# Weights laid out on the host, four buffers of w2, and W_ih loaded last in a four-layer conditioned recurrence

## The chip, the cores and the metric

The kernel runs on one core of a Trainium2 chip. The metric is the device time of one execution in microseconds (us), as a median of runs; less is better. One execution was also recorded by the hardware profiler, and every row below is from that record of the kernel before.

## The reference

The input x is 2 x 2048 x 512 in float32, and cond is 2 x 512. Four layers follow one another, each added to its own input:

```
ae     = layernorm(cond) * ln_g + ln_b                 # 2 x 512
hid    = gelu(ae @ w1 + b1)                            # 2 x 512
xw     = hid @ w2 + b2                                 # w2 is 512 x 8192
xa, xb = two halves of xw, each (2, 512, RANK=8)       # the rank is the fastest index
layer  = base + einsum('bdr,bkr->bdk', xa, xb)         # one 512 x 512 matrix for each of the 2 sequences
x0 = 2*x + x @ layer
x1 = x0 + tanh(x0 @ W_ih.T + cond @ W_hh.T + b_ih + b_hh)
x2 = x1 + lstm(x1; Wx2, Wh2, b2), y = x2 + lstm(x2; Wx3, Wh3, b3)   # 2048 steps each, start state cond
```

## The kernel before

The program has two blocks, and all engines meet at the end of the first before any goes on. The first is `condition()` (L123), which makes `layer`, the transposed `W_ih` and the term of cond in the tanh. The second is `layers_and_recurrence()` (L695). It first takes x through the first two layers in tiles of 256 tokens (L518, L531, with turns of the rows of x at L484 between them), and beside that GpSimd (POOL) cuts Wh2 and Wh3 into three bfloat16 parts each (L577 to L583). Then Wx2 is loaded, and the two recurrences run, one step of each in turn, 2048 steps each, in a loop written out over 40 chunks of 16 steps.

In `condition()` w2 comes in eight pieces of 1024 columns, 2 MB each, on SyncE's (SP's) DMA queue, into three buffers (`NW2 = 3`). The order of the pieces is `ORDER`, the half that makes xb first. The reference has the rank as the fastest index of a column, and the matmuls want all columns of one rank side by side. So `put_by_rank` (L198) copies each piece into one more buffer, `ranked`, which stands in rank order: ScalarE (ACT) copies the first half of it and VectorE (DVE) the second. There is one `ranked`, so copy k waits for product k-1 (`s_xw`). `product(k)` (L393) is 80 small matmuls of TensorE (PE), and it waits for both halves. A buffer of w2 comes free when both copies out of it are done (L309 to L311).

W_hh and W_ih are loaded in row order on GpSimd's queue (L334, L337) and turned on chip: 16 transposes of TensorE each (L381), and four copies out of PSUM by ScalarE (L366, L370). TensorE's order is product 0, turn of W_hh, product 1, turn of W_ih, product 2, the term of cond (L443 to L447), product 3, the turn of the first tile of x (L450). After that products 4 to 7 each make a slice of xa: VectorE masks it (L287), two matmuls multiply it with xb into two rows of `layer` (L460), and VectorE adds `base` (L296).

Of the kernel before, what the change touches and what calls it, by code (L numbers as in the profile page):

```python
# [32 lines left out]
P = 128  # L33
NB = 2
T = 2048
D = 512
# [28 lines left out]
def block_cols(ap, h):  # L65

    return ap[:, P * h:P * h + P]
# [55 lines left out]
def condition(nc, ins, keep, turn):  # L123
    ident, cond_t, layer, wih_t, hterm = keep["ident"], keep["cond_t"], keep["layer"], keep["wih_t"], keep["hterm"]
    W2N = 1024
    NPIECE = 2 * D * RANK // W2N
    NW2 = 3

# [5 lines left out]
    with ExitStack() as ctx:  # L134
# [22 lines left out]
        biases_t = m.sb("biases_t", [P, 2 * NH])  # L157
        wih = m.sb("wih", [P, NH, D])
        whh = m.sb("whh", [P, NH, D])
        whh_t = m.sb("whh_t", [P, NH, D])  # L160
        base = m.sb("base", [P, NH, D])
        w2 = [m.sb(f"w2_{i}", [P, NH, W2N]) for i in range(NW2)]

        ranked = m.sb("ranked", [P, NH, RANK, ND])

# [12 lines left out]
        s_w1, s_b1 = m.sem("c_w1"), m.sem("c_b1")  # L178
        s_whh, s_wih = m.sem("c_whh"), m.sem("c_wih")
        s_bias = m.sem("c_bias")  # L180
        s_base = m.sem("c_base")
        s_w2 = [m.sem(f"c_w2_{i}") for i in range(NW2)]
        s_b2 = m.sem("c_b2")
        s_ranked = [m.sem(f"c_ranked{i}") for i in range(2)]
        s_zero, s_ident, s_select = m.sem("c_zero"), m.sem("c_ident"), m.sem("c_select")
        s_dve = m.sem("c_dve")
        s_sqrt, s_gelu = m.sem("c_sqrt"), m.sem("c_gelu")
        s_whh_t, s_wih_t = m.sem("c_whh_t"), m.sem("c_wih_t")
        s_cond_t, s_ae_t, s_hid_r, s_hid_t = (m.sem(f"c_{n}") for n in ("cond_t", "ae_t", "hid_r", "hid_t"))
        s_turn, s_term_r, s_term_t = m.sem("c_turn"), m.sem("c_term_r"), m.sem("c_term_t")  # L190
        s_b1_t, s_bias_t, s_b2_r = m.sem("c_b1_t"), m.sem("c_bias_t"), m.sem("c_b2_r")
# [4 lines left out]
        V = {}  # L196

        def put_by_rank(copy, eng, k, half):  # L198

            hs = slice(NH // 2 * half, NH // 2 * half + NH // 2)  # L200
            eng.wait_ge(s_w2[k % NW2], (k // NW2 + 1) * DMA)
            if k:
                eng.wait_ge(s_xw, k)
            copy(ranked[:, hs, :, :], w2[k % NW2][:, hs, :].rearrange("p h (d r) -> p h r d", r=RANK)
                 ).then_inc(s_ranked[half], 1)

# [3 lines left out]
        with nc.Block() as block:  # L210
            @block.vector
            def _(dve):
# [47 lines left out]
                def second(k):  # L260
                    put_by_rank(dve.tensor_copy, dve, k, 1)
                    dve.wait_ge(s_xw, k + 1)
                    done(dve.tensor_copy(xb[:, of_piece(ORDER[k])], factor[k % 2][:, 0:ND]), f"xb{k}")
# [17 lines left out]
                for k in range(HALF, NPIECE):  # L281
                    n = ORDER[k]
                    if k == HALF:
                        put_by_rank(dve.tensor_copy, dve, k, 1)
                    dve.wait_ge(s_xw, k + 1)
                    for b in range(NB):
                        step = dve.tensor_scalar(xa[:, b, of_piece(n)], factor[k % 2][:, 0:ND], mask[:, b:b + 1],  # L287
                                                 None, ALU.mult)
                        step.then_inc(s_factor, 1)
                    if k + 1 < NPIECE:  # L290
                        put_by_rank(dve.tensor_copy, dve, k + 1, 1)
                    if k == HALF:
                        dve.wait_ge(s_base, DMA)
                    for b in range(NB):
                        dve.wait_ge(s_layer, NB * n + b + 1)
                        dve.tensor_tensor(layer[b][:, n, :], bank[(NB * n + b) % 4][:, :], base[:, n, :],  # L296
                                          ALU.add).then_inc(s_made, 1)

            @block.sync
            def _(sp):  # L300
                sp.dma_start(cond[:, :], ins["cond"]).then_inc(s_cond, DMA)
                load_blocked(sp, w1[:, :, :], ins["w1"], s_w1)
                for dst, src in ((ln_g, ins["ln_g"]), (ln_b, ins["ln_b"])):
                    for b in range(NB):
                        sp.dma_start(dst[b:b + 1, :], src.rearrange("(o d) -> o d", o=1)).then_inc(s_ln, DMA)
                sp.dma_start(b1[:, :], ins["b1"].rearrange("(h p) -> h p", p=P)).then_inc(s_b1, DMA)
                sp.dma_start(b2_row[:, :], ins["b2"].rearrange("(n i) -> n i", i=W2N)).then_inc(s_b2, DMA)
                for k, n in enumerate(ORDER):
                    if k >= NW2:  # L309
                        for half in range(2):  # L310
                            sp.wait_ge(s_ranked[half], k - NW2 + 1)  # L311
                    load_blocked(sp, w2[k % NW2][:, :, :], ins["w2"][:, W2N * n:W2N * n + W2N], s_w2[k % NW2])
                    if k == 1:
                        turn.load_rows(sp, 0)
                sp.wait_ge(turn.s_turn, NH)
                turn.load_rows(sp, 1)

            @block.gpsimd
            def _(pool):
# [13 lines left out]
                pool.wait_ge(s_w1, DMA)  # L333
                pool.dma_start(whh[:, :, :], ins["W_hh"].rearrange("(a p) i -> p a i", p=P)).then_inc(s_whh, DMA)  # L334
                pool.wait_ge(s_b2, DMA)
                pool.tensor_copy(b2[0:NPIECE, :, :], b2_row[:, :].rearrange("n (d r) -> n r d", r=RANK)).then_inc(s_b2_r, 1)
                pool.dma_start(wih[:, :, :], ins["W_ih"].rearrange("(a p) i -> p a i", p=P)).then_inc(s_wih, DMA)  # L337
                first = 0
# [11 lines left out]
            def _(act):  # L350
# [9 lines left out]
                for h in range(NH):  # L360
                    act.activation(hid_p[:, 0, h, 0:NB], small[:, P + C * h:P + C * h + NB], ACT.Gelu,
                                   bias=b1_t[:, h:h + 1]).then_inc(s_gelu, 1)
                put_by_rank(act.copy, act, 0, 0)
                for k in range(4):
                    act.wait_ge(s_turn, k + 1)
                    act.copy(whh_t[:, k, :], bank[k][:, :]).then_inc(s_whh_t, 1)  # L366
                put_by_rank(act.copy, act, 1, 0)
                for k in range(4):
                    act.wait_ge(s_turn, 4 + k + 1)
                    act.copy(wih_t[:, k, :], bank[k][:, :]).then_inc(s_wih_t, 1)  # L370
                put_by_rank(act.copy, act, 2, 0)
                put_by_rank(act.copy, act, 3, 0)
                turn.copy(act, 0, bank)
                for k in range(HALF, NPIECE):
                    put_by_rank(act.copy, act, k, 0)

            @block.tensor
            def _(pe):
                def turned(rows, k):
                    for a in range(4):  # L380
                        mm = pe.transpose(bank[k][:, P * a:P * a + P], block_cols(rows[:, a, :], k), ident[:, :])  # L381
                    mm.then_inc(s_turn, 1)

                def rows_by_tile(out, columns, moving):
# [8 lines left out]
                def product(k):  # L393
                    n = ORDER[k]
                    for half in range(2):
                        pe.wait_ge(s_ranked[half], k + 1)
                    if 2 <= k < HALF + 2:
# [4 lines left out]
                    for i in range(NI):  # L402
                        for h in range(1 + NH):
                            for j in range(NJ):
                                columns = hid_p[:, i, h - 1, :] if h else select[:, n, i, :]
                                moving = (ranked[:, h - 1] if h else b2)[:, NJ * i + j, :]
                                mm = pe.matmul(to[C * j:C * j + C, :], columns, moving,
# [24 lines left out]
                pe.wait_ge(s_dve, V["hid_p"])  # L432
                product(0)
                pe.wait_ge(s_whh, DMA)
                for k in range(4):
                    turned(whh, k)
                product(1)
                pe.wait_ge(s_wih, DMA)
                for k in range(4):
                    pe.wait_ge(s_whh_t, k + 1)  # L440
                    turned(wih, k)
                product(2)
                rows_by_tile(by_row[:, P:2 * P], cond_p, whh_t).then_inc(s_term_r, 1)  # L443
# [4 lines left out]
                product(3)  # L448
                pe.wait_ge(s_wih_t, 4)
                turn.transpose(pe, 0, bank)  # L450
# [50 lines left out]
class ResidualLayers:  # L501
# [3 lines left out]
    def __init__(self, m, keep, turn):  # L505
        self.layer, self.wih_t, self.hterm, self.turn = keep["layer"], keep["wih_t"], keep["hterm"], turn
        self.s_l0, self.s_l1, self.s_tanh, self.s_x0, self.s_x1, self.s_store = (
            m.sem(f"p_{n}") for n in ("l0", "l1", "tanh", "x0", "x1", "store"))
# [17 lines left out]

    def second(self, pe, u, ho, to):
        if ho == 0:
            pe.wait_ge(self.s_x0, NH * u + NH)
# [628 lines left out]
def build(nc, ins, out):  # L1158
    x1_dram = nc.dram_tensor("x1_t_all", [P, NH, NB, T], F32, kind="Internal").ap()
    with ExitStack() as ctx:  # L1160
# [10 lines left out]
        keep["layer"] = [area[b].rearrange("p (h d) -> p h d", h=NH) for b in range(NB)]  # L1171
        keep["area"] = area
        keep["wih_t"] = area[2].rearrange("p (h d) -> p h d", h=NH)

# [33 lines left out]


# [15 lines left out]
```

## Time and profile before

| | |
|---|---|
| time before, median of 3 runs | 11880.57 us (11880.24 to 11880.81) |
| the profiled execution's own time | 11879.89 us |
| its span, first to last instruction | 11878.0 us |
| TensorE busy | 11821.8 us, 100% of the span |
| first block, `condition()` | 0 to 83.08 us |
| first two layers, six tiles | 83.12 to 259.15 us |
| the first instruction of the recurrence's projections | 262.49 us |

The span is the time from the first to the last instruction on any engine; the time of the run is 1.9 us longer. A busy TensorE is not one at its peak, since matmuls overlap one another in the record. The granted clock of TensorE is a share of full speed: 1.00 is 2.4 GHz, 0.50 is 1.2 GHz.

### The profile page before, as it was taken

How to read it: one execution, taken by the hardware profiler on the slowest of the kernel's cores; microseconds unless marked ns; L12 is line 12 of the kernel's file. 1: busy time of each engine (PE TensorE's matmuls, PEld its weight loads, DVE VectorE, ACT ScalarE, POOL GpSimd, SP SyncE). 2: the span in 40 equal slices, each digit the busy share in tenths (PEclk: the TensorE clock that was granted, in tenths of full speed). 3: DMA queues.
4: the chain of work that ended last, by engine and by line, in shares of the span. 5: the costliest groups of instructions: out<-in, count | busy, mean ns of one | idle time of the engine just before them, and what ended most of it. 6: DMA issues, size and time to landing. Idle time of an engine off the chain costs nothing.

```text
span 11878.0 us, 432877 instructions
## 1 busy us (share of the span) xinstructions
PE 11821.8 (100%) x232412; PEld 2720.0 (23%) x100764; DVE 8287.9 (70%) x46342; ACT 3254.8 (27%) x20602; POOL 1422.2 (12%) x5238
## 2 busy tenths in 40 slices
PE   8999999999999999999999999999999999999999
PEld 5222222222222222222222222222222222222222
DVE  2677777777777777777777777777777777777776
ACT  2222222222222222222222222222222222222222
POOL 4011111111111111111111111111111111111110
PEclk9999999999999999999999999999999999999999
DMA  4000000000000000000000000000000000000000
GB/s 165 25 4 5 4 5 4 5 5 4 5 5 4 5 5 4 4 5 5 4 5 5 4 5 5 4 5 5 5 4 5 5 4 5 5 4 5 5 5 4
DMA packets 374516, 107.65 MB, mean 9 GB/s; under 512 B 349594, under 2 KB 357830, under 8 KB 372436
## 3 DMA queue, kind: packets, MB, share of 16 engines
q1 hardware_dynamic: 362372, 61.96, 2.8%
q8 instruction: 1314, 21.53, 0.8%
q0 software_dynamic: 3504, 11.56, 0.3%
q14 instruction: 766, 6.28, 0.2%
q10 hardware_dynamic: 6560, 6.32, 0.2%
HBM read 62.98 MB, written 16.78 MB: 7 GB/s over the span
## 4 chain that ended last, share of the span: by engine, by line
PE 99%; DVE 0%; issue 0%; ACT 0%; POOL 0%; POOLq 0%
PE bank L80 89%; PE bank L888 7%; PE bank L518 1%; PE bank L531 1%; PE bank L898 0%; PE bank L484 0%; DVE gates_t L1080 0%; DVE wx L544 0%; DVE gates_t L1091 0%; DVE turned L1048 0%; DVE state L1117 0%; DVE state L1114 0%; ACT gate_o L970 0%; DVE state L1110 0%; DVE pre L1086 0%
## 5 line engine op out<-in xcount | busy, mean ns | idle before, releaser
L80 PE MATMUL bank<-wh,state 128*6 128x512 bf16 x197472 | 11056.3, 378 | 8.1 <-DVE state L1117 8.1
L1079 DVE STREAM_TRANSPOSE gates_t<-bank 128x256 f32<-128x256 f32 x4096 | 1844.0, 450 | 2199.2 <-PE bank L80 2197.7
L80 PEld LDWEIGHTS bank<-wh,state 128*6 128x6 bf16 x65824 | 1590.9, 86 | 7374.6 <-issue 6491.0
L965 ACT ACTIVATE gate_if<-pre 128x16 f32<-128x16 f32 x4096 | 899.1, 220 | 7258.1 <-DVE pre L1084 7258.1
L1110 DVE TENSOR_TENSOR state<-gate_o,tanh_c 128x8 f32<-128x8 f32 x4096 | 688.8, 168 | 851.9 <-ACT tanh_c L972 817.0
L1091 DVE STREAM_TRANSPOSE gates_t<-bank 128x128 f32<-128x128 f32 x4096 | 1253.1, 306 | 0.0
L1080 DVE STREAM_TRANSPOSE gates_t<-bank 128x128 f32<-128x128 f32 x4096 | 1123.1, 274 | 0.0
L970 ACT ACTIVATE gate_o<-pre 128x8 f32<-128x8 f32 x4096 | 861.6, 210 | 950.1 <-DVE pre L1097 950.1
L1003 POOL TENSOR_TENSOR y<-x,state 128x8 f32<-128x8 f32 x2048 | 435.3, 213 | 5349.1 <-DVE state L1117 5349.0
L1003 POOL TENSOR_TENSOR x<-x1r,state 128x8 f32<-128x8 f32 x2048 | 435.6, 213 | 4958.9 <-DVE state L1117 4958.9
L972 ACT ACTIVATE tanh_c<-g_c 128x8 f32<-128x8 f32 x4096 | 859.9, 210 | 10.8 <-DVE g_c L1101 10.8
L968 ACT ACTIVATE g_fc<-pre 128x8 f32<-128x8 f32 x4096 | 855.3, 209 | 0.0
L888 PE MATMUL bank<-wx,x1p 128*32 128x128 f32 x16384 | 800.2, 273 | 1.5 <-DVE turned L1048 1.5
L888 PEld LDWEIGHTS bank<-wx,x1p 128*32 128x32 f32 x16384 | 493.6, 110 | 1311.3 <-issue 981.2
L1101 DVE TENSOR_TENSOR_SCAN g_c<-gate_if,g_fc 128x16 f32<-128x16 f32 x4096 | 785.5, 192 | 11.5 <-issue 11.5
L1117 DVE TENSOR_TENSOR state<-state 128x8 f32<-128x8 f32 x4096 | 691.6, 169 | 139.7
L1114 DVE TENSOR_TENSOR state<-state 128x8 f32<-128x8 f32 x4096 | 690.8, 169 | 139.9
L1086 DVE TENSOR_REDUCE pre<-gates_t 128x8 f32<-128x32 f32 x4096 | 763.7, 186 | 0.0
L1097 DVE TENSOR_REDUCE pre<-gates_t 128x8 f32<-128x32 f32 x4096 | 763.2, 186 | 0.0
L1084 DVE TENSOR_REDUCE pre<-gates_t 128x16 f32<-128x64 f32 x4096 | 732.5, 179 | 1.4 <-issue 0.7
L1094 DVE TENSOR_TENSOR g_fc<-gate_if,g_c 128x8 f32<-128x8 f32 x4096 | 689.8, 168 | 0.0
L888 PE MATMUL bank<-wx,x 128*32 128x128 f32 x16384 | 536.3, 273 | 3.7 <-DVE turned L1048 3.7
(123 smaller groups left out, 2952.9 us busy)
## 6 DMA issues: line engine op xcount, KB each, us to landing
w<-in_w SPq DMA_DIRECT2D x8, 2048.0 KB, 13.5
out<-y_rows SPq DMA_DIRECT2D x1020, 8.0 KB, 1.8
wx<-in_x SPq DMA_DIRECT2D x16, 512.0 KB, 5.2
x1p<-x_t_all SPq DMA_DIRECT2D x128, 64.0 KB, 2.7
x1r<-x_t_all SPq DMA_DIRECT2D x128, 64.0 KB, 2.6
x_t_all<-wx ACTq DMA_DIRECT2D x6, 1024.0 KB, 4.8
wx<-in_Wh POOLq DMA_DIRECT2D x8, 512.0 KB, 4.1
wx<-in_Wh POOLq DMA_DIRECT2D x16, 256.0 KB, 4.6
```

What stands on the lines that cost most here:

```text
L80: return pe.add_instruction(mybir.InstMatmult(name=nc.get_next_instruction_name(), engine=mybir.EngineType.PE, ins=[pe.lower_ap(moving), p ...
L888: mm = pe.matmul(proj[l][q % 2][C * j:C * j + C, 0:QN], tokens, w[:, j, QM * q:QM * q + QM, :], start=(h == 0), stop=(h == NH - 1), tile_p ...
L965: act.activation(gate_if[l][:, :, :, 1], pre[l][:, 0:2 * HB].rearrange("p (w n) -> p w n", w=2), ACT.Sigmoid).then_inc(S[l]["if"], 1)
L968: act.activation(g_fc[l][:, :, 0], pre[l][:, 2 * HB:3 * HB], ACT.Tanh).then_inc(S[l]["g"], 1)
L970: act.activation(gate_o[l][:, :], pre[l][:, 3 * HB:], ACT.Sigmoid)
L972: act.activation(tanh_c[l][:, :], g_c[l][:, :, 1], ACT.Tanh).then_inc(S[l]["tanh"], 1)
L1003: pool.tensor_tensor(dst[:, :, :, i:i + 1], src[:, :, :, i:i + 1], part(state[l], 0).rearrange("p h (b o) -> p h b o", o=1), ALU.add).then ...
L1079: dve.transpose(gates_t[l][:, 0:gf, NS * NB:], banked[:, 0:gf]).then_inc(s["trans_if"], 1)
L1080: dve.transpose(gates_t[l][:, gf:ifg, NS * NB:], banked[:, gf:ifg]).then_inc(s["trans_g"], 1)
L1086: dve.tensor_reduce(sums[:, gf:ifg], terms[:, gf:ifg], AXX, ALU.add).then_inc(s["pre_g"], 1)
L1091: dve.transpose(gates_t[l][:, ifg:, NS * NB:], apart).then_inc(s["trans_o"], 1)
L1101: dve.tensor_tensor_scan(g_c[l][:, :, :].rearrange("p n two -> p (n two)"), gate_if[l][:, 0, :, :].rearrange("p n two -> p (n two)"), g_fc ...
```

## The change

The host lays four arrays out otherwise before the kernel is built. W_ih and W_hh are handed over transposed. The columns of w2, and the elements of its bias b2, are put in rank order inside each piece of 1024. Then a piece of w2 arrives as the matmuls read it: `put_by_rank`, `ranked` and their semaphores go, and `product(k)` reads the buffer of w2 itself and waits for its load. A buffer comes free after its product, and there are four. The 32 transposes of W_hh and W_ih and the eight copies out of PSUM go. W_hh is loaded on GpSimd's queue at the place it had; W_ih is loaded on SyncE's queue behind the last piece of w2, and the first matmul that reads it, in the second block, waits for it.

```
-    NW2 = 3
+    NW2 = 4
...
-        wih = m.sb("wih", [P, NH, D])
-        whh = m.sb("whh", [P, NH, D])
-        w2 = [m.sb(f"w2_{i}", [P, NH, W2N]) for i in range(NW2)]
-        ranked = m.sb("ranked", [P, NH, RANK, ND])
+        w2 = [m.sb(f"w2_{i}", [P, NH, RANK, ND]) for i in range(NW2)]
...
                 def second(k):
-                    put_by_rank(dve.tensor_copy, dve, k, 1)
...
-                    if k + 1 < NPIECE:
-                        put_by_rank(dve.tensor_copy, dve, k + 1, 1)
...
                     if k >= NW2:
-                        for half in range(2):
-                            sp.wait_ge(s_ranked[half], k - NW2 + 1)
-                    load_blocked(sp, w2[k % NW2][:, :, :], ins["w2"][:, W2N * n:W2N * n + W2N], s_w2[k % NW2])
+                        sp.wait_ge(s_xw, k - NW2 + 1)
+                    load_blocked(sp, w2[k % NW2][:, :, :, :].rearrange("p h r d -> p h (r d)"),
+                                 ins["w2"][:, W2N * n:W2N * n + W2N], s_w2[k % NW2])
                     if k == 1:
                         turn.load_rows(sp, 0)
+                load_blocked(sp, wih_t[:, :, :], ins["W_ih"], keep["s_wih"])
                 sp.wait_ge(turn.s_turn, NH)
                 turn.load_rows(sp, 1)
...
-                pool.dma_start(whh[:, :, :], ins["W_hh"].rearrange("(a p) i -> p a i", p=P)).then_inc(s_whh, DMA)
+                load_blocked(pool, whh_t[:, :, :], ins["W_hh"], s_whh)
                 pool.wait_ge(s_b2, DMA)
-                pool.tensor_copy(b2[0:NPIECE, :, :], b2_row[:, :].rearrange("n (d r) -> n r d", r=RANK)).then_inc(s_b2_r, 1)
-                pool.dma_start(wih[:, :, :], ins["W_ih"].rearrange("(a p) i -> p a i", p=P)).then_inc(s_wih, DMA)
+                pool.tensor_copy(b2[0:NPIECE, :, :], b2_row[:, :].rearrange("n (r d) -> n r d", r=RANK)).then_inc(s_b2_r, 1)
...
-                put_by_rank(act.copy, act, 0, 0)
-                for k in range(4):
-                    act.wait_ge(s_turn, k + 1)
-                    act.copy(whh_t[:, k, :], bank[k][:, :]).then_inc(s_whh_t, 1)
-                put_by_rank(act.copy, act, 1, 0)
-                for k in range(4):
-                    act.wait_ge(s_turn, 4 + k + 1)
-                    act.copy(wih_t[:, k, :], bank[k][:, :]).then_inc(s_wih_t, 1)
-                put_by_rank(act.copy, act, 2, 0)
-                put_by_rank(act.copy, act, 3, 0)
                 turn.copy(act, 0, bank)
-                for k in range(HALF, NPIECE):
-                    put_by_rank(act.copy, act, k, 0)
...
                 def product(k):
                     n = ORDER[k]
-                    for half in range(2):
-                        pe.wait_ge(s_ranked[half], k + 1)
+                    pe.wait_ge(s_w2[k % NW2], (k // NW2 + 1) * DMA)
...
                 product(0)
+                product(1)
+                product(2)
                 pe.wait_ge(s_whh, DMA)
-                for k in range(4):
-                    turned(whh, k)
-                product(1)
-                pe.wait_ge(s_wih, DMA)
-                for k in range(4):
-                    pe.wait_ge(s_whh_t, k + 1)
-                    turned(wih, k)
-                product(2)
                 rows_by_tile(by_row[:, P:2 * P], cond_p, whh_t).then_inc(s_term_r, 1)
...
     def second(self, pe, u, ho, to):
+        if u == 0 and ho == 0:
+            pe.wait_ge(self.s_wih, DMA)
...
+def laid_out(short, a):
+    if short in ("W_ih", "W_hh"):
+        return a.T
+    if short in ("w2", "b2"):
+        by_rank = a.reshape(a.shape[:-1] + (NH * 2, P, RANK))
+        return by_rank.swapaxes(-1, -2).reshape(a.shape)
+    return a
...
-        a = np.ascontiguousarray(inputs[name])
+        a = np.ascontiguousarray(laid_out(short, np.asarray(inputs[name])))
```

## Rows read from the trace of the kernel before

**Rows 1.** Chain that ended last, in order of time: start us, us, what.

```profile
83.12 14.05 PE bank L518 x64
...
262.49 2.83 PE bank L888 x96
```

**Rows 2.** Windows of two stages: busy us by engine, granted clock, DMA share, GB/s.

```profile
0.00:83.08 83.08, 45.21 (x780) 35.85 (x780) 32.14 (x56) 40.81 (x29) 14.57 (x28) 0.94 0.73 280
...
262.40:11878.00 11615.60, 11598.70 (x230896) 2562.91 (x99248) 8222.29 (x46225) 3182.17 (x20501) 1296.29 (x5120) 1.00 0.03 5
```

**Rows 3.** Timeline of TensorE, 0 to 100 us; in brackets idle before, and releaser.

```profile
38.89 0.55 PE L407 MATMUL cfactor<-b,select 128*32 128x128 f32 x8 [4.61 <-ACT ranked L204]
...
42.77 1.06 PE L388 MATMUL cby_row<-whh_t,cond_p 128*32 128x128 f32 x32
...
44.42 0.33 PE L447 MATMUL csmall<-ident,rows 128*128 128x128 f32 x1
47.05 0.43 PE L407 MATMUL cfactor<-b,select 128*32 128x128 f32 x8 [2.30 <-ACT ranked L204]
...
49.37 1.97 PE L484 MATMUL cbank<-ident,wx 128*128 128x128 f32 x16
...
64.23 0.42 PE L407 MATMUL cfactor<-b,select 128*32 128x128 f32 x8 [1.65 <-ACT ranked L204]
...
67.10 1.98 PE L460 MATMUL cbank<-xb,xa 128*128 128x512 f32 x4 [0.47 <-DVE xa L287]
70.73 0.43 PE L407 MATMUL cfactor<-b,select 128*32 128x128 f32 x8 [1.65 <-ACT ranked L204]
...
77.21 0.43 PE L407 MATMUL cfactor<-b,select 128*32 128x128 f32 x8 [1.64 <-ACT ranked L204]
```

**Rows 4.** Timeline of VectorE and then ScalarE, 0 to 100 us.

```profile
13.20 0.17 DVE L258 COPY hid_p<-hid_p 128x8 f32<-128x8 f32 x1 [1.22 <-ACT hid_p L361]
...
66.69 0.61 DVE L287 TENSOR_SCALAR xa<-cfactor,mask 128x128 f32<-128x128 f32 x2 [2.75 <-PE cfactor L407]
...
82.10 0.69 DVE L296 TENSOR_TENSOR area<-cbank,base 128x512 f32<-128x512 f32 x1 [0.17 <-PE cbank L460]
...
50.06 2.05 ACT L490 COPY wx<-cbank 128x512 f32<-128x512 f32 x4 [3.07 <-PE cbank L484]
...
66.75 3.93 ACT L204 COPY ranked<-w 128x2048 f32<-128x2048 f32 x1 [2.56 <-PE cfactor L407]
```

**Rows 5.** Timeline of SyncE's queue, issues of pieces 2, 5, 7, and of Wx2.

```profile
6.23 3.49 SPq L103 DMA_DIRECT2D w<-in_w  x1
...
38.87 0.37 SPq L103 DMA_DIRECT2D w<-in_w  x1
...
55.90 0.37 SPq L103 DMA_DIRECT2D w<-in_w  x1
...
217.06 2.04 SPq L103 DMA_DIRECT2D wx<-in_Wx  x3
```

**Rows 6.** DMA issues at 6.2, 10, 38, 55, 217 us: KB, us to landing.

```profile
w<-in_w SPq DMA_DIRECT2D x1, 2048.0 KB, 28.1
...
wih<-in_W_ih POOLq DMA_DIRECT2D x1, 1024.0 KB, 12.7
...
w<-in_w SPq DMA_DIRECT2D x1, 2048.0 KB, 10.8
...
w<-in_w SPq DMA_DIRECT2D x1, 2048.0 KB, 8.7
...
wx<-in_Wx SPq DMA_DIRECT2D x2, 1024.0 KB, 14.0
```

**Rows 7.** Windows inside `condition()`, columns as in rows 2.

```profile
26.00:46.00 20.00, 11.39 (x210) 10.29 (x210) 4.37 (x7) 11.04 (x7) 0.00 (x0) 0.83 1.03 407
...
40.00:42.00 2.00, 2.00 (x47) 2.00 (x43) 0.00 (x0) 0.00 (x0) 0.00 (x0) 0.50 1.01 403
```

**Rows 8.** Timeline of GpSimd, its first instruction of the second block.

```profile
83.08 1.01 POOL L1189 MEMSET bias_all<- 128x512 f32 x2 [65.42 <-POOLq L210]
```

More of the change, by code:

```diff
@@ L178, in condition @@
         s_w1, s_b1 = m.sem("c_w1"), m.sem("c_b1")
-        s_whh, s_wih = m.sem("c_whh"), m.sem("c_wih")
+        s_whh = m.sem("c_whh")
         s_bias = m.sem("c_bias")
@@ L183, in condition @@
         s_b2 = m.sem("c_b2")
-        s_ranked = [m.sem(f"c_ranked{i}") for i in range(2)]
         s_zero, s_ident, s_select = m.sem("c_zero"), m.sem("c_ident"), m.sem("c_select")
@@ L187, in condition @@
         s_sqrt, s_gelu = m.sem("c_sqrt"), m.sem("c_gelu")
-        s_whh_t, s_wih_t = m.sem("c_whh_t"), m.sem("c_wih_t")
         s_cond_t, s_ae_t, s_hid_r, s_hid_t = (m.sem(f"c_{n}") for n in ("cond_t", "ae_t", "hid_r", "hid_t"))
-        s_turn, s_term_r, s_term_t = m.sem("c_turn"), m.sem("c_term_r"), m.sem("c_term_t")
+        s_term_r, s_term_t = m.sem("c_term_r"), m.sem("c_term_t")
         s_b1_t, s_bias_t, s_b2_r = m.sem("c_b1_t"), m.sem("c_bias_t"), m.sem("c_b2_r")
@@ L196, in condition @@
         V = {}
[L198 to L205, printed above, removed]
         def of_piece(n):
@@ L282, in _ @@
                     n = ORDER[k]
-                    if k == HALF:
-                        put_by_rank(dve.tensor_copy, dve, k, 1)
                     dve.wait_ge(s_xw, k + 1)
@@ L362, in _ @@
                                    bias=b1_t[:, h:h + 1]).then_inc(s_gelu, 1)
-                put_by_rank(act.copy, act, 0, 0)
-                for k in range(4):
-                    act.wait_ge(s_turn, k + 1)
-                    act.copy(whh_t[:, k, :], bank[k][:, :]).then_inc(s_whh_t, 1)
-                put_by_rank(act.copy, act, 1, 0)
-                for k in range(4):
-                    act.wait_ge(s_turn, 4 + k + 1)
-                    act.copy(wih_t[:, k, :], bank[k][:, :]).then_inc(s_wih_t, 1)
-                put_by_rank(act.copy, act, 2, 0)
-                put_by_rank(act.copy, act, 3, 0)
                 turn.copy(act, 0, bank)
-                for k in range(HALF, NPIECE):
-                    put_by_rank(act.copy, act, k, 0)
             @block.tensor
             def _(pe):
[L379 to L382, printed above, removed]
                 def rows_by_tile(out, columns, moving):
@@ L405, in product @@
                                 columns = hid_p[:, i, h - 1, :] if h else select[:, n, i, :]
-                                moving = (ranked[:, h - 1] if h else b2)[:, NJ * i + j, :]
+                                moving = (w2[k % NW2][:, h - 1] if h else b2)[:, NJ * i + j, :]
                                 mm = pe.matmul(to[C * j:C * j + C, :], columns, moving,
@@ L448, in _ @@
                 product(3)
-                pe.wait_ge(s_wih_t, 4)
                 turn.transpose(pe, 0, bank)
@@ L506, in __init__ @@
         self.layer, self.wih_t, self.hterm, self.turn = keep["layer"], keep["wih_t"], keep["hterm"], turn
+        self.s_wih = keep["s_wih"]
         self.s_l0, self.s_l1, self.s_tanh, self.s_x0, self.s_x1, self.s_store = (
@@ L1172, in build @@
         keep["area"] = area
+        keep["s_wih"] = m.sem("p_wih")
         keep["wih_t"] = area[2].rearrange("p (h d) -> p h d", h=NH)
```

## The prediction

> **What bounds the kernel now.** I read the windows of the stages first. The recurrence holds 11615.6 of the 11878.0 us of span with TensorE busy throughout, and the change touches no instruction of it [rows 2]. All that is touched lies in the first 83.08 us, where TensorE is busy for only 45.21. Then the chain of waits: its pieces from 83.12 us on are TensorE's own [rows 1], and GpSimd's first work of the second block also starts at 83.08, after 65.42 us idle at the block's end [rows 8]. So the two blocks meet at a barrier, and the second starts when the last add of `condition()` is done (82.10 + 0.69 = 82.79; 83.08 for the barrier) [rows 4]. The question is how far that barrier moves to the left.
>
> The timeline of TensorE shows what holds it there. In the last pieces a product starts every 6.49 us (64.23, 70.73, 77.21), each released by ScalarE's copy into `ranked` [rows 3]. That copy takes 3.93 us and starts when the product before is done (66.75) [rows 4]. So ScalarE's copy and the product take turns on one buffer. Earlier pieces wait for the same copy, and for the buffers to come free: three of w2, each held until its copies are done.
>
> Last the transfers, since four buffers are useless if the queue is full already. From 26 to 46 us the DMA engines are at 407 GB/s with a busy share of 1.03: they are full [rows 7]. Piece 2 is issued at 6.23 and lands 28.1 later, at 34.3; piece 5 is issued at 38.87 and lands at 49.7 [rows 5, 6]. That is 15.4 us for three pieces, 5.1 each, with the queue never empty. Only then does the kernel fall behind its transfers: piece 7 is issued at 55.90, when its buffer comes free, and lands at 64.6 [rows 5, 6]. So the copies are the bound of the second half only; in the first half the loads are.
>
> **Part by part.** *Copies gone.* A period of the second half becomes TensorE's own: from the start of a product at 64.23 to that of its two layer matmuls at 67.10, and 1.98 more [rows 3]: 4.85 us in place of 6.49. The 0.47 us in it, in which VectorE makes xa (0.61) [rows 4], stays. VectorE's half of the copy was behind ScalarE's and is worth nothing more.
>
> *Four buffers.* When product 3 is done (about 40 us, below), pieces 4 to 6 are still open, some 13 us of data at 5.1 each. So the queue stays full to the last piece.
>
> *W_ih out of the way.* Its 1 MB is issued between 10 and 11 us and lands 12.7 later, so ahead of piece 2 [rows 6]. Half a piece is 2.6 us. Behind the last piece, it delays none: piece 2 lands at 31.7, piece 4 at 42.0, piece 7 at 34.3 - 2.6 + 5 x 5.1 = 57.2.
>
> *TensorE up to there.* Product 2 starts when piece 2 lands, after a long idle, as the product at 38.89 did; from that start to the end of the last transpose of the term was 44.42 + 0.33 - 38.89 = 5.9 us, slow product included [rows 3]. So 37.6. Product 3 (here already: 36.8) takes 2.3 as from 47.05 to 49.37: 39.9. The turn of x and its copies take 50.06 + 2.05 - 49.37 = 2.7 [rows 3, 4]: 42.6, and piece 4 is there. Three periods of 4.85 bring product 7 to 57.2. Data and engine come to the same time; two arrivals so close rarely cost nothing, and I add 0.2: 57.4.
>
> *The tail* from the start of the last product to the barrier is unchanged: 83.08 - 77.21 = 5.87 [rows 3, 8]. The barrier falls at 63.3, 19.8 us earlier.
>
> *The turns of W_hh and W_ih*, 32 transposes and eight copies, are worth nothing by themselves: they lie in waits for loads. W_hh needs only to land before product 2 ends. *The bias b2* is copied by GpSimd in the same place, now unit-strided; product 0 waits for `hid_p`, done at 13.37 [rows 4].
>
> *W_ih last* is costed at nothing: it lands half a piece after piece 7, at 59.8, and the first matmul that reads it comes 14.05 us of L518 and a turn after the barrier, near 79 [rows 1]. The cover is 19 us; without it the loss is one for one, since TensorE's whole stream stands behind that wait. SyncE issues the next rows of x behind it (they move past a load of half a piece, landing near 62.5), wanted at 77.
>
> *Behind the barrier* all moves together. The one thing that could stay is Wx2: issued at 217.06, landed 14.0 later at 231.1, wanted at 262.49 [rows 1, 5, 6]. Even unmoved it would be there before 242.7.
>
> **Bounds.** Low: if the queue ran at 407 GB/s from 2 us on and the landing had no lag, the 21 MB up to piece 7 (eight pieces, and w1, x, W_hh, base at 1 MB each) would take 51.5 us: 53.5, barrier 59.4, a gain of 23.7. High: if moving W_ih spares nothing, piece 7 lands at 49.7 + 2 x 5.1 = 59.9, barrier 65.8, a gain of 17.3. I take 19.8, since landings were 5.1 us apart over three pieces.
>
> The Trainium skill, DMA: Bandwidth & Descriptors (Specifications), gives about 358 GB/s as a core's share of HBM. By it, the estimate for those 21 MB would be 58.6 us, a barrier near 66.5. The rows show 407 over 20 us, so the measurement decides.
>
> **The rivals.** *A: the transfers are no bound.* Counting engines alone: product 0 at 13.4, slow for 3.9, two products of 2.3, the term 2.0 (42.77 to 44.75), product 3 2.3, the turn 2.7, three periods of 4.85 and the tail: barrier at 49.4, a gain of 33.7, time 11846.2. The full DMA engines [rows 7] speak against it: 21 MB can't be there by 43.5 us.
>
> *B: TensorE falls to half clock between pieces.* After 4.61 us idle the product at 38.89 took 3.9 us, with a granted clock of 0.50 beside it (1.2 GHz); after 2.30 us idle the next took 2.3 [rows 3, 7]. Copies gone means TensorE waits for DMA. My sum has that for product 2. Where product 7 and its two matmuls were also slow, 1.6 + 2.0 us come on top: 11863.7. Against it: from product 3 on TensorE is idle for under 1 us per piece. The Trainium skill, TensorE: Matmul & The Clock Gate (HAM oscillation), tells of a kernel whose every burst behind a DMA wait began slow; that would be this rival.
>
> *C: the last piece shares the engines with what is behind it.* W_ih and two blocks of x rows, 2 MB, are issued while piece 7 is under way; if they are served beside it and not after it, it lands up to one piece later: 62.3, barrier 68.4, time 11865.2. For it: piece 7 took 8.7 us from issue to landing with x behind it [rows 6], 3.6 more than its data. Against it: pieces queued together landed 5.1 us apart, not at once. The Trainium skill, DMA: Bandwidth & Descriptors (Queues, rings and completion order), says that descriptors are consumed in ring order but completion is not first in, first out; the landings here look ordered.
>
> *D: slower.* The recurrence's code is unchanged, but its place in the instruction stream and its semaphore numbers move. It makes 4,096 steps of a layer in 11615.6 us [rows 2]; 4.8 ns on each, 0.17% of one, eat the gain, and 10.6 ns make it slower by over 0.2%. Nothing in the trace gives such a cost, but it is the only stage long enough.
>
> **The numbers.** Made against the profiled execution, 11879.9 - 19.8 = 11860.1; its own time is 0.7 under the median, so I say 11860.4. Chances: the forecast 0.68 (its own range 11856.8 to 11863), A 0.06, B 0.10, C 0.12, D 0.04. 11857 to 11867 holds the forecast, B and C but for their edges, some 0.86. A change of 0.2% is 23.8 us, about what a measurement of this kernel tells from no change; the forecast is 0.17%. Over it lie A and the forecast's edge: faster 0.08; slower D: 0.04; the same 0.88.
>
> **What would show it.** The barrier at 63 us; piece 7 landing near 57; products 4 to 7 spaced 4.9 to 5.2 us and released by the load of w2; DMA full until 57; no ScalarE instruction between the turn of x and the barrier; the first matmul of L531 not waiting for W_ih; the stretch from barrier to end within 1 us of 11794.9. A wrong rate of the loads would make the prediction wrong first, then a change in the recurrence.

## The result, and the profile after

The changed kernel takes 11859.23 us (median of 19 runs, 11857.98 to 11861.79) against 11882.36 us for the kernel before (19 runs, 11879.41 to 11889.36). The ratio is 0.998, with an interval from 0.9974 to 0.9987: faster by 0.2%, or 15 to 31 us. The forecast was 11860.4 us, 19.8 us less. The medians are 23.1 us apart, but the runs of the kernel before spread over 10 us. By the two profiled executions it is 20.5 us: 11878.0 against 11857.5 us of span.

The chain in order of time shows where the second block starts, which stood at 83.12 [rows 1]:

```profile
63.51 14.05 PE bank L474 x64
...
242.88 2.83 PE bank L846 x96
```

19.61 us of the 20.5 are there already at the first row. At the second, the first projection of the recurrence, it is again 19.61 (262.49 before): the two layers take as long as before. The last 0.9 us come out of the recurrence, which no line of the change touches; the builds below differ there by more than that.

TensorE's timeline in `condition()`; L369 is the product, L439 the turn of x, L415 the layer matmuls, and brackets hold the idle time before and what ended it:

```profile
31.94 0.66 PE L369 MATMUL cfactor<-b,select 128*32 128x128 f32 x8 [6.52 <-DMA w<-in_w]
...
38.00 0.43 PE L369 MATMUL cfactor<-b,select 128*32 128x128 f32 x8
...
40.33 1.97 PE L439 MATMUL cbank<-ident,wx 128*128 128x128 f32 x16
43.17 0.43 PE L369 MATMUL cfactor<-b,select 128*32 128x128 f32 x8 [0.88 <-ACT wx L445]
...
48.01 0.43 PE L369 MATMUL cfactor<-b,select 128*32 128x128 f32 x8
...
52.79 0.43 PE L369 MATMUL cfactor<-b,select 128*32 128x128 f32 x8
...
57.61 0.43 PE L369 MATMUL cfactor<-b,select 128*32 128x128 f32 x8
...
60.47 1.98 PE L415 MATMUL cbank<-xb,xa 128*128 128x512 f32 x4 [0.47 <-DVE xa L269]
```

Product 2 waits 6.5 us for its load. Product 4 waits 0.88 us for ScalarE's copies of the turned rows of x; no product waits for a copy into `ranked` any more. From product 4 on a product starts every 4.8 us (6.49 in [rows 3]), and products 5 to 7 start right behind the matmuls before them. Product 7 starts at 57.61, 5.90 us ahead of TensorE's first start in the second block (5.91 before). Its load follows: first the issue in SyncE's timeline, then the time from issue to landing of piece 7, and of W_ih behind it:

```profile
40.45 0.37 SPq L103 DMA_DIRECT2D w<-in_w  x1
...
w<-in_w SPq DMA_DIRECT2D x1, 2048.0 KB, 17.1
area<-in_W_ih SPq DMA_DIRECT2D x1, 1024.0 KB, 19.4
```

40.45 + 17.1 = 57.55: data and engine meet within 0.1 us. The windows below have the columns of [rows 2]. Around product 2 the granted clock is 0.50; from product 4 to the last it is 1.00.

```profile
42.00:62.00 20.00, 17.16 (x339) 11.28 (x337) 6.95 (x15) 1.07 (x3) 0.00 (x0) 1.00 0.99 385
30.00:36.00 6.00, 4.06 (x80) 3.76 (x84) 0.00 (x0) 0.00 (x0) 0.00 (x0) 0.50 1.04 412
```

### The profile page after: what moved, and what is told of

It reads as the page before. It is cut to its first block, busy times and chain, and to the rows that moved or that the text cites. A ratio compares the mean times of both kernels' runs of the same rounds, so it can differ in the third digit from the quotient of the medians.

```text
span 11857.5 us, 432769 instructions
## 1 busy us (share of the span) xinstructions
PE 11815.3 (100%) x232380; PEld 2699.6 (23%) x100732; DVE 8264.1 (70%) x46334; ACT 3198.9 (27%) x20586; POOL 1419.8 (12%) x5237
## 4 chain that ended last, share of the span: by engine, by line
PE 99%; DVE 0%; issue 0%; ACT 0%; POOL 0%; POOLq 0%
PE bank L80 90%; PE bank L846 8%; PE bank L474 1%; PE bank L489 1%; PE bank L856 0%; PE bank L439 0%; DVE wx L502 0%; DVE gates_t L1038 0%; DVE gates_t L1049 0%; DVE state L1075 0%; DVE turned L1006 0%; DVE state L1072 0%; ACT gate_o L928 0%; DVE state L1068 0%; DVE pre L1044 0%
```

## Experiments

The theory, called L, has four parts: the loads up to piece 7 and TensorE's chain behind piece 2 now reach product 7 together; W_ih's place is worth half a piece; the turns lay in waits for loads; the copies held the rest. Each run below sets L against a rival with a letter of its own. The measure is the barrier, taken as TensorE's first start in the second block (83.12 before, 63.51 after). Runs are single profiled executions where nothing else is said. The changed kernel once more, on another chip, gave a barrier of 63.20, 0.1 us under the range expected, and 11859.20 us (median of 11). So the barrier moves by some 0.3 us by itself.

> The changed kernel once more, unchanged, on the same chip as the other runs of this call, to see how far the barrier moves by itself. All theories: barrier 63.3 to 64.0 us, 18.5 to 23 us under the kernel before.

**Three buffers** (`NW2 = 3`).

> The changed kernel with three buffers of w2 in place of four. The measure is the barrier: where TensorE's first instruction of the second block stands (83.1 us before the change, 63.5 after). Theory L (the loads up to piece 7 and TensorE's chain behind piece 2 now come to the same time, and the queue is full with three buffers as well): piece 7 is issued only after product 4, near 46 us, but pieces 5 and 6 are then still open; it lands at 57.5, barrier 63.3 to 64.3. Rival F (the fourth buffer is what keeps the queue full): piece 7 starts late by a piece, barrier 66 to 69.

Barrier 63.93, 11859.56 us, and product 7 does not wait for its load. The fourth buffer is worth nothing that stands out of the 0.3 us; F falls. **Two buffers** (`NW2 = 2`):

> The changed kernel with two buffers of w2 (three gave a barrier at 63.9, four 63.2 to 63.5). Theory L: with two, a piece is issued only when the piece two ahead of it is used up, so pieces 4, 6 and 7 start on a nearly empty queue and lose 1 to 2.5 us between them: barrier 65 to 67.5. Rival N (two are enough as well, the engines wait for bytes and not for buffers): barrier under 64.2.

Barrier 68.63, 11865.95 us: later than either said. Piece 6 was issued only at 48.67, when its buffer came free, and piece 7 at 53.52. So the queue ran low: from 48 to 51 us the loads moved 130 GB/s. The issue of piece 6, the window from 46 to 56 us, and product 7, which waited for its piece:

```profile
48.67 0.37 SPq L103 DMA_DIRECT2D w<-in_w  x1
...
46.00:56.00 10.00, 8.92 (x139) 5.66 (x131) 3.33 (x8) 0.00 (x0) 0.00 (x0) 0.85 0.85 323
...
62.73 0.43 PE L369 MATMUL cfactor<-b,select 128*32 128x128 f32 x8 [1.67 <-DMA w<-in_w]
```

Piece 6 landed at 56.2 (7.5 us behind its issue) and piece 7 at 62.7 (9.2 us). Those 6.5 us between the two are 1.4 more than the 5.1 of a full queue; W_ih and rows of x had been issued right behind piece 7, as in the prediction's rival C. Product 4 also fell to half clock here, after 3.04 us idle. So the step from two buffers to three is worth 4.7 us, from three to four none.

**W_ih early**, the load moved back to GpSimd's queue, ahead of the biases:

> The changed kernel with W_ih loaded on GpSimd's queue where it was before, already transposed, and not behind the last piece. Theory L: its 1 MB is again ahead of piece 2 and of all later ones, so each lands 2.6 us later: piece 2 at 34.4, barrier 65.8 to 66.3. Rival E (engines alone set the barrier, transfers are hidden): barrier 63.3 to 63.7.

```profile
60.26 0.43 PE L369 MATMUL cfactor<-b,select 128*32 128x128 f32 x8 [0.28 <-DMA w<-in_w]
...
66.16 14.05 PE L474 MATMUL bank<-wx,area 128*128 128x256 f32 x64 [1.05 <-PEq L195]
```

Barrier 66.16: 2.65 us later than in the changed kernel, 2.96 later than in its second run, and product 7 waits for its load. E falls.

**The rank layout alone**, with W_hh and W_ih loaded and turned as before:

> The other half of the change alone: w2 and b2 laid out by rank on the host, no copies, four buffers; W_hh and W_ih as before, loaded in row order on GpSimd's queue and turned on chip behind products 0 and 1. Theory L: W_ih's 1 MB is ahead of the pieces again, so piece 2 lands at 34.4 and piece 7 at 60.1; the turns fall into TensorE's waits for pieces 1 and 2 and cost nothing: barrier 65.8 to 66.4, as with W_ih early alone. Rival T (32 transposes and eight copies are on the path): 68 to 72.

```profile
65.77 14.05 PE bank L494 x64
```

Barrier 65.77, 11861.05 us. This half alone brings 17.35 of the 19.61 us, and the turns cost nothing: with them the barrier is not later than in the run before, which had no turns (66.16). T falls. **The other half alone**, the kernel before with W_hh and W_ih transposed on the host and W_ih last:

> The kernel before with only the W_ih and W_hh half of the change: both transposed on the host, no turns on chip, W_ih loaded last; the copies of w2 into rank order stay, and three buffers. Theory L (the copies held the second half, the turns of the weights lay in waits for loads): only piece 2 lands 2.5 to 3 us earlier, and the chain of copies behind it is as before: barrier 79.7 to 80.5. Rival T (the turns and their copies out of PSUM, 4.1 us of TensorE and 4.1 of ScalarE, were on the path): barrier 72 to 76.

Barrier 83.90, 11883.95 us: nothing gained, and 3.4 us past the upper end of L. T, which said a gain of 7 us or more, falls too. Product 3, the turn of x behind it, the window around them and the barrier:

```profile
44.73 0.66 PE L399 MATMUL cfactor<-b,select 128*32 128x128 f32 x8 [2.31 <-ACT ranked L202]
...
49.16 2.61 PE L469 MATMUL cbank<-ident,wx 128*128 128x128 f32 x16
...
44.00:48.00 4.00, 3.27 (x64) 3.03 (x68) 0.39 (x1) 0.68 (x1) 0.00 (x0) 0.50 0.85 296
...
83.90 14.05 PE bank L504 x64
```

That product takes 4.4 us, where it took 2.3 before [rows 3], and the granted clock is 0.50. I had taken the turns for work that costs nothing. But in the kernel before they stood where TensorE would have waited for a copy, and so could have kept its clock up. The test puts idle transposes there, whose result nobody reads:

```
                 product(0)
+                for k in range(4):
+                    for a in range(4):
+                        pe.transpose(bank[k][:, P * a:P * a + P], ident[:, :], ident[:, :])
                 product(1)
+                # the same 16 again
                 product(2)
```

> The kernel with only the W_ih and W_hh half of the change (copies of w2 kept) had its barrier at 83.9, against an expected 80.1; its product 3 took 4.4 us where that of the kernel before took 2.3, with the clock at 1.2 GHz. This run adds 16 transposes of the identity on TensorE behind product 0 and 16 behind product 1, where the turns of W_hh and W_ih had stood, with no copies behind them; nothing reads their result. Theory W (the turns were idle work that kept the clock up, and taking them away slowed product 3 and the turn of x): product 3 again under 2.6 us, barrier 79.5 to 82 (the upper end if vector work starts late again). Rival S (the chain of copies is serial from product 0 on, whatever the clock, and the late start of product 0 alone explains the miss): product 3 still over 4 us, or, with a start at the time of the kernel before, barrier 81.5 to 84.

```profile
44.47 0.43 PE L399 MATMUL cfactor<-b,select 128*32 128x128 f32 x8 [2.30 <-ACT ranked L202]
...
46.79 1.97 PE L475 MATMUL cbank<-ident,wx 128*128 128x128 f32 x16
...
44.00:48.00 4.00, 3.53 (x91) 3.34 (x92) 1.21 (x7) 0.93 (x3) 0.00 (x0) 1.00 0.93 341
...
80.38 9.95 PE L510 MATMUL bank<-wx,area 128*128 128x256 f32 x45 [1.06 <-PEq L208]
```

Product 3 takes 2.3 us again, the granted clock from 44 to 48 us is 1.00 where it was 0.50, and the barrier is at 80.38, as L had said for the kernel without the filler. So W is borne out, and S falls: 32 transposes that compute nothing gain 3.5 us, against the 0.3 by which the barrier moves by itself. Product 3 starts at 44.73 and 44.47 in the two runs; from there to the end of the turn it is 7.04 and 4.29 us, so 2.75 of the 3.5 are there.

**Half the loads** (rows 0 to 255 of w2 alone, read twice; the kernel leaves out the other half of w2's rows):

> The changed kernel, but only the first half of the rows of w2 is loaded (1 MB a piece), and each product reads these two blocks twice, so that part of its result stands for other rows; TensorE's work is the same. Theory L: pieces land 2.6 us apart, loads no longer hold anything back, and what is left is the engines' chain: barrier 50 to 53. Rival E (engines alone set the barrier already): barrier 63 to 63.7.

Barrier 54.87. So the loads hold 8.6 us, and E falls; but L's own figure was 2 to 5 us too low. Product 2 still waited for its piece, and then there is a stall of 1 us that no other engine explains:

```profile
24.04 0.43 PE L369 MATMUL cfactor<-b,select 128*32 128x128 f32 x8 [3.43 <-DMA w<-in_w]
...
30.27 0.42 PE L369 MATMUL cfactor<-w,hid_p 128*32 128x128 f32 x8 [1.03 <-issue]
...
54.87 14.05 PE bank L474 x64
```

Product 2 starts 7.9 us earlier here than in the changed kernel (24.04 against 31.94), and from there to the barrier it is 0.7 us less. So most of the 8.6 us come through product 2: TensorE's chain itself begins at a load.

**The turn of x early** (`turn.transpose(pe, 0, bank)` moved from behind `product(3)` to ahead of `product(2)`) shortens TensorE's chain and leaves the loads:

> The changed kernel with the turn of the first tile of x moved on TensorE from behind product 3 to ahead of product 2, where TensorE waits 6.5 us for piece 2. Its 2.0 us of transposes and the 0.9 us wait for the copies leave TensorE's chain behind piece 2. Theory L (loads and chain come to product 7 together, so shortening the chain alone gives nothing): TensorE is ready for product 7 near 54, piece 7 lands at 57.5 as before, barrier 63.0 to 63.5. Rival E (TensorE's chain alone sets the barrier, the loads are there in time): barrier 59.5 to 61.

```profile
42.40 0.43 PE L369 MATMUL cfactor<-b,select 128*32 128x128 f32 x8 [2.56 <-DMA w<-in_w]
...
57.56 0.43 PE L369 MATMUL cfactor<-b,select 128*32 128x128 f32 x8 [0.26 <-DMA w<-in_w]
...
63.46 14.05 PE L474 MATMUL bank<-wx,area 128*128 128x256 f32 x64 [1.05 <-PEq L195]
```

Barrier 63.46, 11858.94 us: nothing gained, as L said, and E falls. But TensorE was not ready near 54 us, as L had it: product 4 waits 2.56 us for its load, and products 6 and 7 wait 0.3 us each for theirs. With the shorter chain the loads alone set the pace; in the changed kernel chain and loads come to product 7 within 0.1 us of each other.

**The last piece in two halves**, on top of that. The last piece comes as two loads of 1 MB, ranks 0 to 3 with the semaphore `s_last` and ranks 4 to 7 with `s_w2`:

```
+                    if k == NPIECE - 1:
+                        pe.wait_ge(s_last, DMA)
+                    else:
+                        pe.wait_ge(s_w2[k % NW2], (k // NW2 + 1) * DMA)
...
+                        if i and k == NPIECE - 1:
+                            pe.wait_ge(s_w2[k % NW2], (k // NW2 + 1) * DMA)
```

> The kernel of turn_early, and the last piece of w2 loaded as two transfers of 1 MB, by rank; product 7 starts on the first half when it has landed and waits for the second before its second half. Theory L: the first half lands 2.6 us ahead of the second, so 1.2 us of product 7 are done when piece 7 is complete at 57.5: barrier 62.0 to 62.6, some 21 us under the kernel before. Rival E: barrier as in turn_early.

Barrier 63.75, 11859.91 us (median of 11): a miss. Product 4 came after 2.92 us of waiting and fell to half clock (1.2 GHz), and that put TensorE's chain behind the loads again; product 7 starts at 57.84 without a wait:

```profile
42.12 0.43 PE L378 MATMUL cfactor<-b,select 128*32 128x128 f32 x8 [2.92 <-DMA w<-in_w]
...
45.97 2.39 PE L424 MATMUL cbank<-xb,xa 128*128 128x512 f32 x4 [0.52 <-DVE xa L270]
...
57.84 0.43 PE L378 MATMUL cfactor<-b,select 128*32 128x128 f32 x8
...
44.00:46.00 2.00, 1.48 (x29) 1.02 (x21) 0.44 (x2) 0.00 (x0) 0.00 (x0) 0.50 1.04 414
```

From the start of product 4 to that of product 5 it is 6.2 us here and 4.9 in the run before, where the same product came after 2.56 us of waiting and the granted clock stayed at 1.00. So this run does not show what the split is worth with the clock up.

**W_hh last, too**, behind piece 7 on SyncE's queue, with the term of cond made behind the last layer matmuls:

> The kernel of turn_early (barrier 63.5, product 7 at 57.6 behind its load) with W_hh, too, loaded behind the last piece of w2; its term of cond is made behind the last layer matmuls. Theory L: another 1 MB less ahead of piece 7 is another 2.6 us: product 7 starts at 54.9 to 55.3; the term then ends the block, 1.0 us of matmuls, a copy, a transpose and four small adds behind the last layer matmul at 59.8: barrier 62.6 to 63.2, little gained. Rival E (loads are not what product 7 waits for): product 7 at 57 or later, barrier over 64.5.

```profile
33.89 0.43 PE L369 MATMUL cfactor<-b,select 128*32 128x128 f32 x8 [2.56 <-DMA w<-in_w]
...
35.66 0.68 PE L369 MATMUL cfactor<-b,select 128*32 128x128 f32 x8
...
54.49 0.43 PE L369 MATMUL cfactor<-b,select 128*32 128x128 f32 x8 [0.30 <-DMA w<-in_w]
...
62.30 14.05 PE L474 MATMUL bank<-wx,area 128*128 128x256 f32 x64 [1.21 <-PEq L195]
```

Product 7 is 3.1 us earlier, still behind its load: L holds and E falls, though product 7 and the barrier are 0.4 and 0.3 us earlier than L's ranges. Product 3 fell to half clock here, after 2.56 us of waiting: its second half took 2.3 us in place of 1.3. The barrier, 62.30, is the earliest of all at full loads. And yet the time is 11862.10 us (median of 11, 11860.73 to 11863.81), above the 11859.23 of the changed kernel. From the first projection (241.66) to the end it takes 11617.2 us, where the changed kernel took 11614.6 both times. TensorE's timeline in the recurrence:

```profile
4216.46 3.41 PE L80 MATMUL bank<-wh,state 128*6 128x512 bf16 x59
4220.61 2.32 PE L80 MATMUL bank<-wh,state 128*6 128x512 bf16 x37 [0.75 <-issue]
...
7817.36 2.32 PE L80 MATMUL bank<-wh,state 128*6 128x512 bf16 x37 [1.13 <-issue]
```

The same stretch of the changed kernel has 96 matmuls without a break (`again`):

```profile
4217.36 5.35 PE L80 MATMUL bank<-wh,state 128*6 128x512 bf16 x96
```

The two stops are 3597 us apart, one lap of the loop of 40 chunks. The loop has three laps, so it jumps back twice. SyncE issues its loads for the first chunk of the second and third laps at 4219.22 and 7815.59, and the stops begin at 4219.9 and 7816.2: they stand just behind the two jumps. At 624 us, where the first lap is entered without a jump, there is none. No engine or load releases them. So 1.9 of the 2.6 us are stops in which TensorE waits for nothing that the profile shows. No instruction of the loop differs between the two kernels, and both run 232380 matmuls. What differs is where the loop stands in TensorE's program (one instruction earlier in the program as built), and the order of loads and instructions ahead of it. **The same with 16 idle transposes behind `product(0)`** moves every later instruction of TensorE and leaves the loads as they are:

```
                 product(0)
+                for k in range(4):
+                    for a in range(4):
+                        pe.transpose(bank[k][:, P * a:P * a + P], ident[:, :], ident[:, :])
```

> The kernel with W_hh last, whose recurrence had two stops of TensorE of 0.75 and 1.13 us, one lap of the loop apart, that no engine or load releases, and took 11617.2 us where the changed kernel took 11614.6. This run adds 16 transposes of the identity behind product 0, whose result nobody reads; they fall into a wait and move all later instructions of TensorE by 16 matmuls. Theory P (the stops come from where the loop's instructions stand in TensorE's stream): the stops are gone or of another length, the recurrence takes 11613.5 to 11615.5 us, time near 11858.3. Rival Q (they come with something else of this kernel, such as its loads or its order on the other engines): two stops of 0.7 to 1.2 us again, 11616.5 us or more, time near 11862. The barrier under both: 61.8 to 62.7.

It takes 11858.42 us (median of 11, 11858.20 to 11860.35; the ratio to the kernel before 0.9979, 0.9970 to 0.9988); no run of it is as slow as the fastest without the transposes. All waits of TensorE from 300 to 11800 us follow (us in total, times, longest), first with W_hh last, then with the transposes:

```profile
PE bank L80 <- DVE state L1075: 8.3, 5, 2.4
PE bank L846 <- DVE turned L1006: 2.8, 2, 1.7
PE bank L80 <- issue: 1.9, 2, 1.1
```

```profile
PE bank L80 <- DVE state L1078: 8.1, 5, 2.4
PE bank L849 <- DVE turned L1009: 2.8, 2, 1.7
```

The chain of the latter:

```profile
63.16 15.74 PE bank L477 x64
...
244.21 2.83 PE bank L849 x96
```

The stops are gone, and from the first projection to the end it takes 11858.5 - 244.21 = 11614.3 us: P is borne out, Q falls. Which part of a jump back costs the time stays open, and only this one shift was tried. The barrier, 63.16, is later than P said: product 4 came at 39.28, after 2.91 us of waiting, and fell to half clock. The execution profiled was the slowest of its eleven (11860.35, the others up to 11859.07): its first 64 matmuls behind the barrier took 15.74 us where the others took 14.05, at a granted clock of 0.79 from 63 to 71 us. Its median is 0.8 us below the changed kernel's, on another chip and inside the spread of both. The two aren't told apart, and nothing here is shown to be faster than the changed kernel at full loads.

## Why the prediction was right, point by point

The barrier: 63.3 forecast, 63.47 measured at GpSimd's first start behind it, the mark of [rows 8] (TensorE's is 63.51). *Copies gone*: the period was to be 4.85 us, and is 4.8. That the copies held the second half is shown by the rank layout alone. *W_ih out of the way*: 2.6 us forecast, 2.65 to 2.96 when undone; piece 2 landed at 6.26 + 25.6 = 31.9 (31.7 forecast). *W_ih last*: it lands at 60.3 (59.8), 19 us ahead of its reader, which waits for nothing. *TensorE up to there*: the last transpose of the term ends at 38.1 (37.6), since piece 2 landed 0.2 later and product 2 ran at half clock to its end; product 4 starts at 43.17 (42.6). *Piece 7*: 57.55 (57.2).

*The meeting* of the two, priced at 0.2, had no row behind it, and it is not seen: product 7 starts at TensorE's own pace, 0.06 us behind its load. TensorE's chain alone was forecast to reach product 7 at 57.2 and came 0.4 later; that the 0.2 hid half of this is luck. So the sign that products 4 to 7 would be released by loads did not show, and they stand 4.8 apart and not 4.9 to 5.2. The other signs did: the DMA engines' share is 1.03 from 42 to 57 us, and from the barrier to the end it is 11794.0 us (11794.9 forecast). That shortening TensorE's chain alone gains nothing is shown by the early turn. The loads hold it twice: at piece 2, where the chain begins (half the loads), and at piece 7 (the early turn).

*The time*: the interval of 15 to 31 us lies on both sides of the 23.8 (0.2%) that the prediction took as the limit of "the same", and the medians, 23.1 apart, are just inside it. By the profiled executions it is 20.5 us where the forecast said 19.8. The barrier gave 0.2 less than forecast, and the recurrence 0.9 that nothing had forecast. The prediction's step from the profiled execution to the median, 0.7 us, leads from 11860.1 to 11860.8 and not to 11860.4, which changes nothing.

*Four buffers*: the queue stayed full, as argued, but so it would have with three. *The turns*: worth nothing, as said, within this change. With the copies left in, that step is wrong: there they keep the clock up, and the half of the change about W_hh and W_ih alone gained nothing.

The rivals. A, transfers no bound: refuted by W_ih early and half the loads. B, half clock at product 7: not here, the granted clock was 1.00 from product 4 on. But two buffers, the split piece and the last run show that it is close: in all three product 4 fell to half clock, after 2.9 to 3.0 us of waiting. The length of the wait alone does not tell: product 4 of the early turn came after 2.56 us and stayed at 1.00, product 3 with W_hh last came after the same 2.56 and fell, and product 2 of half the loads ran at 1.00 after 3.43. C, piece 7 served beside what is behind it: not here, it landed 5.1 us behind piece 6 and 0.3 later than forecast. With two buffers, on a queue that had run low, there are 1.4 us of it. D, a longer recurrence: not in the changed kernel (0.9 us shorter). W_hh last shows the mechanism, the place in the instruction stream, at 1.9 us of stops, far under the 19.8 at which it would have decided. From first projection to end the builds here took between 11612.9 (W_ih early) and 11618.8 us (copies kept); apart from the two stops, that spread has no cause that I can show.

## What to carry to other kernels

Before a copy is taken off a chain, work out when its input lands: counting engines alone gave 33.7 us here, and the barrier moved 19.6, because the loads set both where TensorE's chain begins and when its last piece is there. The order of loads is then worth its bytes: 1 MB moved behind the last piece was 2.65 us or more at the barrier. Work that looks idle may hold up TensorE's clock: with the copies kept, transposes in its waits were worth 3.5 us, and in the changed kernel the turns were worth nothing. So take such work away and look at the granted clock of what comes behind it.

## What was not expected of the hardware

A VectorE add with two inputs in SBUF that starts behind a GpSimd copy ends only behind that copy. The add of ln_b, L240 of the kernel with the copies kept, started behind GpSimd's copy of b2; in the changed kernel, L227, both started together:

```profile
8.19 2.00 POOL L335 COPY b<-b_row 8x1024 f32<-8x1024 f32 x1
...
8.35 2.40 DVE L240 TENSOR_TENSOR ae<-square,ln_b 2x512 f32<-2x512 f32 x1
```

```profile
8.32 1.57 POOL L317 COPY b<-b_row 8x1024 f32<-8x1024 f32 x1
...
8.32 0.68 DVE L227 TENSOR_TENSOR ae<-square,ln_b 2x512 f32<-2x512 f32 x1
```

It took 2.40 us against 0.68, ending 0.56 behind the copy. All fourteen traces go that way: in the six where the add started behind the copy it took 1.40 to 2.40 us and ended 0.54 to 0.56 behind it, and in the eight where it started ahead of the copy or with it, it took 0.68. Product 0 was 2.3 us later with the copies kept than in the kernel before (19.52 against 17.18), 1.7 of it from this add and the rest from the late load of ln_b. That isn't what its barrier missed by: with the filler the add took 0.68, product 0 started at 19.06 since piece 0 landed only at 14.9, and product 3 came 0.3 us apart in the two. The Trainium skill, SBUF — State Buffer (Who interferes with whom), says that the two engines share a pair of ports as an exclusive lock, that a VectorE instruction with two SBUF inputs contends there with a GpSimd one that reads SBUF, and that the order of issue decides who blocks. The rows agree.

And TensorE's stops of 0.75 and 1.13 us, one behind each jump back of the loop, came in one trace of fourteen, with code moved ahead of the loop, and went when 16 transposes were put there.
